# Hadamard rotation by channel halves, a new step order, and a new opening

### Which function is being tuned?

```python
# per batch of x [512, 256]; 16 heads of 16; latent 64
a = layernorm(x)
q = a @ Wq
latent = (a @ Wk + a @ Wv) @ W_down
k, v = latent @ W_up_k, latent @ W_up_v
s = clip(q_h @ k_h.T / 16) * exp(-1e-4 * |i - j|)       # for each head h
o = softmax(s) @ v_h
x1 = x + layernorm(concat(o) @ Wo)
xh = layernorm(x1) @ H                                  # H: Hadamard 256, entries +-1/16
scale = max(max|xh| over channels, 1e-5) / 7
xq = clip(round(xh / scale), -8, 7) * scale
out = x1 + layernorm(xq @ ternary(weight).T)
```

### What was edited?

The 256-channel Hadamard matrix is [[H, H], [H, -H]] with H of 128. VectorE now writes the sum and the difference of the channel halves of x1 (x1_fold). GpSimd scales them, with twice the mean subtracted from the sum alone, and the rotation multiplies each half with one matrix of 128x128: as many matmuls as before, with 128 output columns and not 256. The step tables are drawn up anew: in TENSOR_STEPS other stages follow 19 of the 32 steps, before 23. SyncE waits for the stores of q and k apart and issues q's spread ahead of k's. In the opening the ternary weights, the tables and the path flag come ahead of v, and all four splits ahead of the second batch's normalisation.

```diff
 TENSOR_STEPS = {
-    0: [("z", 0, 0), ("z", 1, 0)], 2: [("pv_end", 3, 0), ("pv_end", 3, 1), ("pv_end", 3, 2)], 4: [("xT", 0, 0)], 5: [("xT", 1, 0)],
-    6: [("pv_end", 3, 3)], 7: [("lat", 0, 0), ("q", 0, 0)], 9: [("q", 0, 1), ("x1T", 0, 0)], 10: [("pv", 0, 0)],
-    12: [("x1T", 1, 0), ("pv", 0, 1)], 13: [("pv", 0, 2)], 14: [("k", 0, 0), ("pv", 0, 3)], 15: [("k", 1, 0)],
-    17: [("v", 0, 0), ("xh", 0, 0)], 18: [("xh", 1, 0), ("pv", 1, 0)], 20: [("pv", 1, 1)], 21: [("pv", 1, 2)], 22: [("pv", 1, 3)],
-    24: [("q", 1, 0), ("q", 1, 1)], 26: [("y", 0, 0), ("y", 0, 1)], 27: [("pv", 2, 0), ("y", 1, 0)], 28: [("y", 1, 1), ("pv", 2, 1)],
-    29: [("pv", 2, 2), ("qintT", 0, 0)], 30: [("pv", 2, 3)],
+    0: [("z", 0, 0), ("z", 1, 0)], 2: [("pv_end", 3, 0), ("pv_end", 3, 1)], 4: [("pv_end", 3, 2)], 5: [("xT", 0, 0)], 6: [("xT", 1, 0)],
+    7: [("pv_end", 3, 3)], 8: [("lat", 0, 0)], 10: [("q", 0, 0), ("q", 0, 1), ("x1T", 0, 0), ("x1T", 1, 0)],
+    12: [("pv", 0, 0), ("pv", 0, 1), ("k", 0, 0)], 14: [("pv", 0, 2)], 15: [("k", 1, 0), ("pv", 0, 3)],
+    17: [("v", 0, 0), ("xh", 0, 0), ("pv", 1, 0)], 19: [("xh", 1, 0), ("pv", 1, 1)], 21: [("pv", 1, 2)], 22: [("pv", 1, 3)],
+    24: [("q", 1, 0), ("q", 1, 1)], 26: [("y", 0, 0), ("y", 0, 1)], 28: [("pv", 2, 0), ("y", 1, 0), ("y", 1, 1), ("qintT", 0, 0)],
+    30: [("pv", 2, 1), ("pv", 2, 2), ("pv", 2, 3)],
 }
 SCALAR_STEPS = {
-    7: [("load_res", 0), ("z_apply", 0), ("z_apply", 1)], 11: [("z_apply", 2), ("x1T", 0)],
-    13: [("x1T", 1), ("load_x", 0), ("z_apply", 3)], 20: [("round_x", 0)], 22: [("round_x", 1)], 26: [("round_x", 2), ("round_x", 3)],
-    31: [("qintT", 0)],
+    7: [("z_apply", 0), ("load_res", 0)], 11: [("x1T", 0), ("x1T", 1)], 13: [("z_apply", 1), ("z_apply", 2), ("load_x", 0)],
+    18: [("z_apply", 3)], 20: [("round_x", 0)], 21: [("round_x", 1)], 27: [("round_x", 2), ("round_x", 3)], 30: [("qintT", 0)],
 }
 VECTOR_STEPS = {
-    0: [("z", 0)], 2: [("z", 1), ("x1_make",), ("z_stats",)], 3: [("x1_stats",), ("z_moments",)], 4: [("x1_moments",)],
-    5: [("xT", 0), ("xT", 1)], 7: [("lat", 0)], 9: [("heads_end", 3)], 11: [("q_split", 0)],
-    14: [("x1_low", 0), ("x1_low", 1), ("k_split", 0), ("k_split", 1), ("den_invert",)], 16: [("v", 0)], 17: [("heads", 0)],
-    19: [("act_scales",)], 20: [("v", 1)], 26: [("x_stats",), ("x_moments",), ("heads", 1), ("y", 0), ("q_split", 1), ("quantize",)],
-    31: [("y", 1), ("y_stats",), ("y_moments",), ("heads", 2)],
+    0: [("z", 0)], 2: [("z", 1), ("x1_make",), ("z_stats",), ("x1_stats",), ("z_moments",)],
+    5: [("x1_fold",), ("x1_moments",), ("xT", 0)], 7: [("xT", 1)], 10: [("heads_end", 3), ("lat", 0), ("q_split", 0), ("x1_low", 0)],
+    11: [("x1_low", 1)], 12: [("k_split", 0)], 13: [("den_invert",)], 14: [("k_split", 1), ("heads", 0)],
+    16: [("v", 0), ("v", 1), ("act_scales",)], 23: [("x_stats",), ("x_moments",)],
+    27: [("q_split", 1), ("heads", 1), ("y", 0), ("quantize",)], 31: [("y", 1), ("y_stats",), ("y_moments",), ("heads", 2)],
 }
-POOL_STEPS = ["rstd4", "x1_apply", ("q", 0), ("k", 0), "heads_normalize", ("k", 1), "add_out", "x_apply", ("q", 1), "rstd2"]
-SYNC_STEPS = [("own", "spread", 1), ("a", "gather_den"), ("a", "pack_den"), ("a", "compact", 1), ("a", "return_den"),
-              ("pre", "store_q", 0), ("pre", "store_k", 0), ("a", "spread_den"), ("pre", "spread", 0), ("own", "compact", 0),
-              ("pre", "store_q", 1), ("pre", "store_k", 1), ("c", "store_out")]
+POOL_STEPS = ["rstd4", "x1_apply", ("q", 0), ("k", 0), ("k", 1), "heads_normalize", "add_out", "x_apply", ("q", 1), "rstd2"]
+SYNC_STEPS = [("own", "spread", 1), ("a", "gather_den"), ("a", "compact", 1), ("a", "pack_den"), ("pre", "store_q", 0),
+              ("a", "return_den"), ("pre", "store_k", 0), ("a", "spread_den"), ("pre", "spread", 0), ("pre", "store_k", 1),
+              ("pre", "store_q", 1), ("c", "store_out"), ("own", "compact", 0)]
 
...
-        hadamard = sb("hadamard", [P, DC, D], F16)
+        hadamard = sb("hadamard", [P, P], F16)
...
-                (hadamard[:], c_hadamard), (headmask[:], c_headmask),
+                (hadamard[:], c_hadamard[:, 0, 0:P]), (headmask[:], c_headmask),
...
             def spread(b, c):
 
                 scored = STEPS * (c + 1) // 2
                 if not (isinstance(b.number, int) and b.number == 0):
                     sp.wait_ge(scores_ready, count(STEPS, b.other(-1), scored))
-                sp.wait_ge(qk_stored[c], 16 * STORES * (b.number + 1))
+                sp.wait_ge(q_stored[c], 16 * (b.number + 1))
                 mine = slice(c * PAIRS // 2, (c + 1) * PAIRS // 2)
                 q_rows = q_dram[c].rearrange("(pair row) hl n -> (row hl) pair n", pair=PAIRS // 2)
                 k_rows = k_dram[c].rearrange("(pair row) hl n -> hl row pair n", pair=PAIRS // 2)
                 for again in range(2):
                     sp.dma_start(q_rep[again:P:2, mine].rearrange("p a v n -> p a (v n)"), q_rows).then_inc(rep_spread[c], 16)
+                sp.wait_ge(k_stored[c], 16 * (b.number + 1))
+                for again in range(2):
                     for hl in range(2):
                         sp.dma_start(k_rep[2 * again + hl:P:4, mine].rearrange("p a v n -> p a (v n)"), k_rows[hl]).then_inc(rep_spread[c], 16)
 
...
-                            ins = mm(tokens(bank)[:, n, :], x1_hl[:, hl, c, t * P:(t + 1) * P], hadamard[:, c, :],
-                                     start=(c == 0 and hl == 0), stop=(c == DC - 1 and hl == 1))
+                            ins = mm(tokens(bank)[:, n, c * P:(c + 1) * P], x1_hl[:, hl, c, t * P:(t + 1) * P], hadamard[:],
+                                     start=(hl == 0), stop=(hl == 1))
...
-            def up_weights():
-                pe.wait_ge(second_loaded, 16 * SECOND)
-                pe.wait_ge(setup_dve, 3)
-                for w, up in enumerate((w_up_k, w_up_v)):
-                    for ci in range(DC):
-                        ins = mm(scores_ps[:, 2 + w, ci * D:(ci + 1) * D], w_latT[:, ci * P:(ci + 1) * P], up[0:LAT, :], start=True, stop=True)
+            def up_weights(w, up):
+                for ci in range(DC):
+                    ins = mm(scores_ps[:, 2 + w, ci * D:(ci + 1) * D], w_latT[:, ci * P:(ci + 1) * P], up[0:LAT, :], start=True, stop=True)
                 ins.then_inc(setup_pe, 1)
 
             def weight_norms():
@@ -728,13 +727,14 @@
                 pe.wait_ge(setup_dve, 3)
                 lat_stage(b, 0, 0)
                 k_stage(b, 0, 0)
+                up_weights(0, w_up_k)
+                up_weights(1, w_up_v)
                 k_stage(b, 1, 0)
-                up_weights()
-                v_stage(b, 0, 0)
+                turn_ternary()
                 for piece in range(2):
                     q_stage(b, 1, piece)
                 weight_norms()
-                turn_ternary()
+                v_stage(b, 0, 0)
                 pe.wait_ge(setup_dve, SETUP_DVE)
 
             opening_batch(Batch(0, 0, 2))
@@ -863,8 +863,8 @@
                 act.wait_ge(second_loaded, 16 * SECOND)
                 nc.scalar.activation(squares[:, 0], wq[:], ACT.Square)
                 load_x(b.other(1), 0)
-                act.wait_ge(setup_pe, 3)
                 for w in range(2):
+                    act.wait_ge(setup_pe, 3 + w)
                     ins = nc.scalar.activation(squares[:, 1 + w].rearrange("p c n -> p (c n)"), scores_ps[:, 2 + w, :], ACT.Square)
...
+                elif n == 3:
+                    nc.gpsimd.tensor_tensor(m["neg_mean_twice"][:], m["neg_mean"][:], m["neg_mean"][:], ALU.add).then_inc(ln_ready[n], 1)
+                    pool.wait_ge(ln_ready[n], b.number + 1)
+                    nc.gpsimd.tensor_tensor(m["shift"][:], m["neg_mean_twice"][:], m["rstd"][:], ALU.mult)
...
             def x1_apply(b):
                 m = ln[3]
+                pool.wait_ge(x1_folded, b.number + 1)
                 rstd(3, b)
                 for t in range(T):
-                    ins = nc.gpsimd.tensor_scalar(x1n[:, t, :], x1[:, b.slot, t, :], m["neg_mean"][:, t:t + 1], m["rstd"][:, t:t + 1],
-                                                  ALU.add, ALU.mult)
+                    nc.gpsimd.tensor_scalar(x1n[:, t, 0:P], x1n[:, t, 0:P], m["neg_mean_twice"][:, t:t + 1], m["rstd"][:, t:t + 1],
+                                            ALU.add, ALU.mult)
+                    ins = nc.gpsimd.tensor_scalar(x1n[:, t, P:D], x1n[:, t, P:D], m["rstd"][:, t:t + 1], None, ALU.mult)
                 ins.then_inc(x1n_ready, 1)
...
-                for name, c in SPLITS[:3]:
+                for name, c in SPLITS:
                     split(b, name, c)
                 x_apply(b.other(1))
-                split(b, *SPLITS[3])
...
+            def x1_fold(b):
+                dve.wait_ge(x1_ready, b.number + 1)
+                left, right = x1[:, b.slot, :, 0:P], x1[:, b.slot, :, P:D]
+                v.tensor_tensor(x1n[:, :, 0:P], left, right, ALU.add)
```

(61 more changed lines are left out.)

### What did one profiled run look like?

How to read it: one execution, slowest core, us unless ns; L and a number is a source line. 1 busy time by engine, 2 the same in 40 slices (tenths; PEclk the granted TensorE clock), 3 DMA queues, 4 the chain that set the end, 5 groups by cost and what they waited for, 6 DMA issues and landing times.

```text
span 1563.8 us, 35962 instructions
## 1 busy us (share of the span) xinstructions
PE 1389.1 (89%) x12330; PEld 587.4 (38%) x12330; DVE 1107.5 (71%) x2604; ACT 1162.5 (74%) x1252; POOL 911.5 (58%) x1188
## 2 busy tenths in 40 slices
PE   5789998999999999999999999999999999999842
PEld 3223333433433343333333433433343343334321
DVE  5547777777777777777777777777777777776643
ACT  0677877878787787878778787877778787778822
POOL 4335665655666665557666655766665566656233
PEclk9899999999999999999999999999999999999975
DMA  5355455455455545645554555555455555545320
GB/s 167 126 156 156 149 170 156 147 177 179 155 162 169 161 150 168 187 149 157 169 171 151 161 185 153 155 168 179 147 157 184 164 156 165 179 144 160 95 66 28
DMA packets 174540, 241.44 MB, mean 154 GB/s; under 512 B 28320, under 2 KB 145184, under 8 KB 174496
## 3 DMA queue, kind: packets, MB, share of 16 engines
q1 hardware_dynamic: 140160, 206.78, 43.2%
q10 hardware_dynamic: 34336, 34.08, 6.7%
HBM read 154.80 MB, written 69.21 MB: 143 GB/s over the span
## 4 chain that ended last, share of the span: by engine, by line
PE 36%; POOL 25%; DVE 14%; issue 8%; DMA 8%; SPq 6%; ACT 1%; POOLq 0%; DVEq 0%
PE heads_ps L641 13%; PE scores_ps L628 8%; SPq L421 6%; DVE ln_stats L1025 5%; PE misc_ps L530 5%; DMA den_spread<-den_scratch 4%; POOL out_sb L976 4%; POOL ln_rstd L928 4%; POOL xn L946 4%; POOL q_hl L967 3%; POOL k_hl L967 3%; DVE x L1100 3%; DMA den_scratch<-den_inv 3%; PE misc_ps L571 2%; POOL k_hl L965 2%
## 5 line engine op out<-in xcount | busy, mean ns | idle before, releaser
L838 ACT ACTIVATE probs<-scores_ps 128x1024 f32<-128x1024 f32 x768 | 777.1, 1025 | 312.1 <-PE scores_ps L628 308.0
L641 PE MATMUL heads_ps<-probs,v_sb 128*32 128x512 f32 x4096 | 533.1, 604 | 36.9 <-ACT probs L845 33.8
L1162 DVE TENSOR_TENSOR diagonal<-scores_ps,comp 128x1024 f32<-128x1024 f32 x256 | 310.6, 1213 | 175.8 <-PE scores_ps L628 175.3
L628 PE MATMUL scores_ps<-q_rep,k_rep 64*128 64x128 f16 (+2 forms) x5120 | 363.1, 252 | 47.1 <-ACT probs L838 27.5
L628 PEld LDWEIGHTS scores_ps<-q_rep,k_rep 64*128 64x128 f16 x5120 | 157.1, 94 | 505.9 <-issue 279.3
L845 ACT ACTIVATE probs<-diagonal 128x2048 f32<-128x2048 f32 x128 | 243.9, 1906 | 0.0
L972 POOL TENSOR_TENSOR heads_c<-heads_c,den_spread 128x1024 f32<-128x1024 f32 x32 | 75.7, 2366 | 231.6 <-DMA den_spread<-den_scratch 231.6
L1079 DVE SCALAR_TENSOR_TENSOR weighted<-misc_ps,edges 128x384 f32<-128x384 f32 x256 | 130.3, 551 | 66.7 <-PE misc_ps L541 66.3
L921 POOL TENSOR_TENSOR ln_neg_mean<-zero,ln_moments 128x4 f32<-128x4 f32 x128 | 37.9, 296 | 208.6 <-DVE ln_moments L1033 208.6
L641 PEld LDWEIGHTS heads_ps<-probs,v_sb 128*32 128x32 f32 x4096 | 87.8, 108 | 174.7 <-issue 145.7
L965 POOL TENSOR_TENSOR q_hl<-weighted,zero 128x768 f16<-128x768 f32 x64 | 94.3, 1473 | 92.7 <-DVE weighted L1079 92.7
(11 more groups left out here) (110 smaller groups left out, 1555.2 us busy)
## 6 DMA issues: line engine op xcount, KB each, us to landing
q_rep<-q_scratch SPq DMA_DIRECT2D x128, 384.0 KB, 3.8
k_rep<-k_scratch SPq DMA_DIRECT2D x256, 192.0 KB, 4.4
q_scratch<-q_hl SPq DMA_DIRECT2D x64, 384.0 KB, 2.3
k_scratch<-k_hl SPq DMA_DIRECT2D x64, 384.0 KB, 3.0
x_in<-in_L_attn_x_dram ACTq DMA_DIRECT2D x32, 512.0 KB, 3.6
heads_c<-heads SPq DMA_DIRECT2D x256, 64.0 KB, 2.3
x_res<-in_L_attn_x_dram ACTq DMA_DIRECT2D x32, 512.0 KB, 4.9
den_spread<-den_scratch SPq DMA_DIRECT2D x256, 64.0 KB, 2.4
```

The costliest lines, as they stand in the source:

```text
L628: ins = mm(scores_ps[:, place + par, at:at + n * P], k_rep[rows, pair, kv_, k_cols], q_rep[rows, pair, qv_, q_cols], start=True, stop=True)
L641: ins = mm(heads_ps[W32 * g:W32 * (g + 1), :], v_sb[:, b.slot, kt, at:at + W32], probs[:, quad % 2, g, kt, :], start=(kt == 0), stop=(kt = ...
L838: nc.scalar.activation(flat[:, :, at:at + S], scores_ps[:, place:place + 2, :], ACT.Exp, scale=EXP_SCALE).then_inc(off_probs, 1)
L1162: v.tensor_tensor(diagonal[:, quad % 2, 2 * two:2 * two + 2, :], scores_ps[:, place:place + 2, :], comp[:].rearrange("p t n -> p (t n)").u ...
```

### How fast was the old version?

| what | value |
|---|---|
| median of 3 runs | 1568.07 us |
| profiled execution, time and span | 1565.73 us, 1563.8 us |
| mean granted TensorE clock | 0.976 of full speed |
| busy share of the span: TensorE, VectorE, ScalarE, GpSimd | 89%, 71%, 74%, 58% |
| busy from 0 to 40 us: TensorE, VectorE, ScalarE, GpSimd | 21.65, 21.49, 3.00, 18.88 us |
| busy from 200 to 1400 us: the same | 1123.17, 900.33, 953.44, 755.47 us |
| granted clock from 200 to 1400 us | 1.00 |

### What happened to the run time?

The kernel now needs 2.3% less time.

The changed kernel takes 1532.78 us (median of 4 runs, 1529.63 to 1534.01) against 1568.18 us for the kernel before, a ratio of 0.9769 (95% interval 0.9741 to 0.9796): 35 us faster. The forecast was 1539 us, with 1517 to 1562 us as the range.

The account below looks back on a forecast made before the run. TensorE was taken to bound the steady part. Per batch 0.85 + 0.44 us, about 1.3, less a third gave 0.9 us, 27 us in all; with 2 us from the opening, 1568 - 27 - 2 = 1539 us, range 1517 to 1562.

Parts of the forecast that it names:

- That TensorE alone sets the pace: Steady part: TensorE, busy 1123 of 1200 us, bounds the kernel at 45.4 us per batch; the other engines have slack.
- What the new order is worth: TensorE's step table: score units interrupted at 19 places, before 23, saving 4 x 0.11 = 0.44 us per batch.
- The price of a boundary: Score units on TensorE: one alone takes 0.33 us, two together 0.55 us, so each boundary removed saves 0.11 us.
- That the halved Hadamard columns give 0.85 us per batch: Rotation of x1 on TensorE: 16 matmuls per batch, each about 0.053 us shorter with 128 columns, saving about 0.85 us.
- The price named: VectorE gets about 1.4 us more per batch at about 75% busy; GpSimd gets twice as many, shorter instructions before x1's transposes.
- a general third: Discount for added work and new waits: the 1.3 us saved per batch was cut to 0.9 us.
- The way to a slower kernel that the prediction named: x1's transposes: TensorE waits 1.5 us per batch, plus half a microsecond elsewhere; about 1590 us, chance of slower 0.11.
- The opening: Before the loop: filling VectorE's wait of about 4 us for TensorE with ternary weights and tables should bring 2 us.

### Why was the prediction right, and where it was not?

The time (1539 us forecast, 1532.8 us measured) and the direction were right. Three of its steps were not, and their errors cancelled, so that the time came out so close is luck. The main cause of the gain is the new order of stages in the three step tables of TensorE, ScalarE and VectorE: alone they took the kernel from 1571.2 us to 1510.5 us.

**That TensorE alone sets the pace.** This was read from its busy share (1123 of 1200 us) and from a stretch of the chain of work that ended last. It missed that this chain was TensorE for 36% only in the old kernel, with GpSimd at 25%. The same chain over a whole batch (start, us, what):

```profile
727.77 0.39 PE scores_ps L628 x4
...
740.59 0.57 PE misc_ps L541 x4
...
742.29 0.47 DVE den_inv L1085
742.78 1.45 DMA den_scratch<-den_inv
...
747.93 2.13 DMA den_spread<-den_scratch
...
752.52 1.47 POOL k_hl L965
...
766.97 0.21 POOL y_shift L940
...
767.79 1.27 DVE x L1100 x3
...
771.91 1.19 DVE diagonal L1162
```

TensorE has 13.4 us of it, from 727.8 to 741.2 us. The old kernel was held by a ring: x1 made on VectorE, the inverted denominators (den_inv) 20.2 us later, through DRAM to GpSimd's scaling of the heads in 8.1 us, GpSimd's row of work 16.8 us, 0.4 us back to x1. That is the batch of 45.4 us, and the chain passes den_inv once in every batch from 200 to 1400 us. Moving the inversion and its spread forward, with TensorE's program as it was, made the kernel 15.5 us faster (ratio 0.990), and GpSimd's share of the chain fell from 25% to 2%. This account had forecast 30 to 42 us; it did not see how near the next limit lay. TensorE's path is the second limit, 0.4 us below the ring (45.0 us per batch). Joining TensorE's groups in the old kernel, with the other engines' tables as they were, made it 62 us or 19.5 us slower. In these two the chain hardly leaves TensorE, ScalarE and VectorE (GpSimd 3% and 4%): TensorE waited 55.1 us or 33.8 us for Exps, against 17.0 us, and 29.4 us or 13.5 us for VectorE's diagonal products, against 9.0 us, all from 200 to 1400 us.

**What the new order is worth.** It was put at 0.44 us per batch, four boundaries of 0.11 us. It is worth 1.9 us: with the three new step tables alone a batch takes 43.5 us, not 45.4 us, and the kernel 1510.5 us. This is the main cause of the measured gain: 61 us of it from the tables, of which the rest of the change gives 25 us back. The tables shorten both limits. TensorE's busy time per batch falls from 42.5 us to 40.8 us with the tables alone. In the ring, the time from x1 to the inverted denominators falls from 20.2 to 17.3 us, as VectorE inverts them at step 13, ahead of k's second half. In that kernel the chain goes another way round, through GpSimd's splits of q and k and the store of k, and GpSimd has 38% of it: a ring still holds it. Which single move brings how much was not tried. The price of a boundary, a place where other stages interrupt the score units, is borne out only in part: with the groups of the changed kernel pulled apart again, batches at full clock took 0.4 us more or 1.2 us more, 0.7 us on average. Left out was that joined stages save as well: two output projections of 4 matmuls take 2 x 1.06 us, one of 8 takes 1.92 us.

**That the halved Hadamard columns give 0.85 us per batch.** They do at TensorE: its busy time on these matmuls fell from 54.5 us for 416 to 33.5 us for 432, that is from 2.1 to 1.2 us per batch of 16. But nothing of it reaches the time. The price named, VectorE's two additions and GpSimd's scaling of x1 in eight pieces in place of four, was discounted by a general third. In the old kernel it lies in the ring: the new rotation alone lengthened the time from x1 to the inverted denominators by 2.5 us and the kernel by 79 us. In the new order TensorE waits 1.55 us per batch for the eight pieces, and leaving the rotation out makes the kernel faster, 1518 us and not 1533 us. With four pieces in place of eight, which changes the arithmetic, it takes 1495 us. Per batch the rotation as it stands is about even (44.13 us with it, 44.01 us without); most of the 15 us is lost at the end, below. The way to a slower kernel that the prediction named, a wait of 1.5 us at the transposes, did come true in size. It was outweighed because the order brought over four times what had been credited to it.

**The opening.** In the two profiled executions it ended 2.0 us earlier, as forecast (the flag at 41.2 us, before at 43.2 us). But the first score unit starts at 42.5, 44.4, 44.7 and 42.9 us in four kernels with the new opening, and at 44.5, 44.2, 41.9, 42.9, 48.0, 47.1 and 44.2 us in seven with the old one. A gain from it is not shown.

**The end.** The prediction had no term for it. While the pipeline emptied, 12 us were lost again: the lead over the old kernel, taken at the inversion of the denominators, fell from 47.3 to 34.9 us between batches 29 and 31, and batch 31 took 50.3 us. Timeline of the changed kernel there:

```profile
1427.69 2.36 POOL L978 TENSOR_TENSOR heads_c<-heads_c,den_spread 128x1024 f32<-128x1024 f32 x1 [12.99 <-DMA den_spread<-den_scratch]
1428.26 1.81 DVE L1137 TENSOR_SCALAR xscale<-absmax 128x4 f32<-128x4 f32 x1
...
1430.01 2.34 POOL L982 TENSOR_TENSOR out_sb<-out_sb,x 128x1024 f32<-128x1024 f32 x1
...
1430.20 2.16 DVE L1141 TENSOR_TENSOR xscale_sq<-xscale 128x4 f32<-128x4 f32 x1
...
1433.56 0.61 PE L630 MATMUL scores_ps<-q_rep,k_rep 64*128 64x256 f16 x4 [3.41 <-DVE diagonal L1173]
1434.10 1.93 PE L643 MATMUL heads_ps<-probs,v_sb 128*32 128x512 f32 x8
```

and by windows (window, length, busy us with counts of TensorE, weight loads, VectorE, ScalarE, GpSimd, then granted clock, DMA share, GB/s):

```profile
1432.00:1436.00 4.00, 2.44 (x14) 0.37 (x16) 1.50 (x2) 1.28 (x2) 0.35 (x1) 0.60 0.38 131
1436.00:1442.00 6.00, 5.29 (x31) 3.35 (x28) 1.82 (x2) 5.39 (x6) 0.00 (x0) 0.50 0.00 0
```

Two tiny instructions of VectorE, 0.17 and 0.13 us elsewhere, took 1.81 and 2.16 us beside two large ones of GpSimd. Diagonal scores came late, TensorE stood still for 3.4 us, and then its granted clock was at half, 1.2 of 2.4 GHz, so that eight products took 1.93 us and not 1.07 us. In the kernel without the rotation the two came 0.9 us before GpSimd's:

```profile
1423.99 0.17 DVE L1125 TENSOR_SCALAR xscale<-absmax 128x4 f32<-128x4 f32 x1
...
1424.29 0.13 DVE L1129 TENSOR_TENSOR xscale_sq<-xscale 128x4 f32<-128x4 f32 x1
...
1424.88 2.37 POOL L972 TENSOR_TENSOR heads_c<-heads_c,den_spread 128x1024 f32<-128x1024 f32 x1 [14.43 <-DMA den_spread<-den_scratch]
```

Its batch 31 took 39.7 us with the clock at 1.00 from 1418 to 1442 us. These 10.6 us are most of the 15 us by which it is faster than the changed kernel. The two other kernels that have both the rotation and the new tables show the collision as well, once each and in batch 31: with four pieces 2.10 and 2.17 us and a batch 31 of 47.0 us, with the groups pulled apart 1.07 and 2.18 us and 49.6 us. None of the other eight kernels shows it. Part of the loss is not from there: the changed kernel's granted clock was already down at 0.57 from 1414 to 1420 us. That the collision starts the rest is read from the traces; it was not tried by itself.

What stays open: what the new orders of SyncE and GpSimd do for the better or worse. What each of the three tables brings by itself is open too. The kernel with the three tables alone takes 1510.5 us, and with those orders and the new opening 1518.1 us, but the intervals of the two ratios (0.9592 to 0.9657 and 0.9638 to 0.9696) overlap. In the latter the scaling of the heads comes after one more split of k, which shortens the ring's third piece, from that scaling to the shift that x1 waits for, to 15.0 us, while VectorE waits 44.7 us in 27 times for the packed denominators.

### What carries over to other kernels?

In a software pipeline an engine that is 94% busy may still be no more than the second limit. Find instructions that come once per iteration, follow who releases whom until the first comes round again, and look for idle time in each piece. The pieces add up to the period in any case; it is when none of them has slack that a stage placed later anywhere in that ring lengthens every iteration, however much work it saves elsewhere. The chain that ended last tells whether a ring is tight: it then goes round it once per iteration. Move what the ring waits for to the front of each engine's row first, and join matmul groups after that. A saving on one engine that puts more and smaller instructions on another has to be priced at the place where the first waits for the second.

### What did the runs show of the hardware?

- GpSimd took 0.45 us for 128x128 with an addition and a multiplication, 0.61 us for 128x128 with a multiplication alone, and 0.54 us (a quarter of 2.16 us for four) for 128x256 with both. Halving a piece hardly cuts it, and the simpler operation was the slower one.
- VectorE's and GpSimd's instructions on SBUF can exclude each other for a whole instruction: a 128x4 operation of VectorE that began 0.57 us into a GpSimd one took 1.81 us and ended with it, at 1430.07 and 1430.05 us; it takes 0.17 us alone. A reciprocal of 128x4 took its usual 0.18 us beside the next GpSimd instruction. The Trainium skill, "SBUF — State Buffer", section "SBUF: two separate sides", says that the two engines share a port pair as an exclusive lock held for the whole instruction, and names which VectorE instructions need it: those in a two-port mode, and those with two inputs in SBUF against a GpSimd instruction that reads SBUF. The trace agrees in that VectorE's instruction ended with GpSimd's.
- With the groups of the changed kernel pulled apart again, 13 of 25 batches had a mean granted clock of 0.96, one of them with TensorE busy for 43.4 of 45.8 us, and 12 had 1.00, one of them with 40.6 of 44.5 us.
